# A two-layer graph network on eight cores: the degree chain column by column, the own degree and the first residual moved forward, the last products by halves, and a new plan of loads

## The chip, the cores and the metric

The program runs on the 8 cores of one Trainium2 chip. Every core runs the same instructions on its own rolled copy of the inputs and writes its own 512 columns of the result; nothing is exchanged between the cores. The metric is the device time of the slowest core, in microseconds (us). The profile shows one execution, and its page is that of the slowest core, core 1. Engines are named as in the profile: PE (TensorE matmul), DVE (VectorE), ACT (ScalarE), POOL (GpSimd) and SP (SyncE, which issues nearly all DMAs).

## The reference

```python
def _L0_gnn_ref(input, adj, weight, bias):
    a = adj + jnp.eye(n, dtype=adj.dtype)
    d = jax.lax.rsqrt(jnp.sum(a, axis=1))
    adj_norm = d[:, None] * a * d[None, :]
    support = input @ weight
    return adj_norm @ support + bias

def _L1_gnn_ref(z, dist_matrix, W, B):       # CUTOFF 1.0, MU 1.0, SIGMA 0.5
    msg = z @ W + B
    sens = jnp.exp(-(1.0 / r - 1.0 / mu) ** 2 / (2.0 * sigma * sigma))
    weights = jnp.where(dist_matrix < CUTOFF, sens, 0.0)
    return weights @ msg

h = jnp.maximum(_layernorm(x, axis=-1), 0.0)
x = x + _L0_gnn_ref(h, adj, L0_gnn_weight, L0_gnn_bias)
h = jnp.maximum(_layernorm(x, axis=-1), 0.0)
x = x + _L1_gnn_ref(h, adj, L1_gnn_W, L1_gnn_B)
```

x is 4096 x 128 and adj is 4096 x 4096, float32 (64 MB). A row's degree is its sum over all of adj's columns, and layer 0's product scales each source token by d, so no product over a source tile can start before that tile's whole row of adj has been read and summed.

## The kernel before

Each core computes layer 0 for all 4096 tokens, since layer 1 needs every token's message, and layer 1 for its own 512 tokens only. adj without the own rows is cut into cells of 256 x 256 (256 KB): cell (r, g) has target pair r (0 to 13) and source pair g (0 to 15). The own rows come as 8 pieces of 1 MB (`adj_own`), each for four source tiles.

**Steps.** Step s makes the products with source pair s. `order_of_products` writes PE's order out: for each s, seven *products* of two cells each, for the target slabs j = 0 to 6 (`cell_products`, L550 when the two cells lie at one stride in `store`, L555 when they are taken one by one), one *degree* item (`degree_sums`, L532) for step s + 1, placed ahead of slab j = `DEGREE_AT[s]`, and from step 7 on an *own* item (`own_pieces`, L569) as the first of a step. I number the degrees by the step that they are for: degree 9 is made within step 8. Degree 14, that of the own rows, is made by L526. After step 13 come the own item 14 (two pieces, of which the second needs degree 14's scaled support), and then for each slab n the two products of source pairs 14 and 15 and the residual (`finish`, L597), with layer 1's stages a few slabs behind.

**Degree to support.** For step s, DVE adds up row s of cells as its loads land (`sum_row`: L844, L847, L851, L861), folds it (L872, L877) and adds the part that came from earlier columns (L882). I call the end of L882 *fold s*. PE turns the sum into a column per tile (L532), and ACT runs a chain of small instructions on it (`scale_support`, L680 to L706): logarithm and exponential for a first inverse root, one Newton step, the product with the layer norm's factor, and the scaling of the support tile. Only then may step s's products begin. Each stage of the chain handles two columns (four for degree 14) and the next stage waits for the last of them.

**Bank 7.** Degrees and own products are both written to bank 7. A degree waits until DVE has added the last own product into `own_acc` (`add_own_products`, L977 or L980); for own items 7 to 12 that add stands right behind a fold in DVE's order.

**Loads.** SP issues everything in the order of `order_of_loads`. `place` gives each cell a slot in SBUF; a load waits until the slot's last product is done (`multiplied`) and its last sum (`summed`), and for the slots at the end until a row is folded (`row_folded`). Cells that can't stay are loaded a second time (`AGAIN`). Piece p of the own rows is loaded after row `OWN_LOAD[p]`.

**Edges.** Layer 1's weights are made in place, two tiles at a time: DVE masks (L907), ACT inverts in four passes (L717 to L722), DVE divides (L913), ACT takes the exponential (L726), each one step later than the one before. `EDGE_TILES` says how many tiles are begun in which step; 14 is the end of the steps, 15 and up the slabs of the end.

The planner's cost numbers (`CELL_TIME` and the like) choose slots; they are no measurements of this trace and are not used below.

## Time and profile before

| | us |
|---|---|
| median of 2 runs | 357.96 (357.64 to 358.28) |
| the profiled execution | 358.88 |
| its span, core 1 | 357.3 |
| spans of the other cores | 350.6 to 354.6 |
| PE busy on core 1 | 320.0 |
| DVE busy | 249.5 |
| ACT busy | 153.3 |
| read from HBM | 79.95 MB |

A busy share alone says little here: the DMAs fill the first third of the span, PE the rest, and DVE decides in between when rows are ready. PE's idle times, and what ended them, are the thing to read. The profiled execution is 0.92 us above the median.

### The profile page before, as it was taken

To read this page: it belongs to the slowest core of one execution; us is meant where nothing else is said; L and a number is where in the kernel's file an instruction comes from. 1 tells how busy PE (TensorE), PEld (TensorE's weight loads), DVE (VectorE), ACT (ScalarE), POOL (GpSimd) and SP (SyncE) were. 2 spreads that over 40 slices of the span, in tenths; PEclk is the share of its full clock that TensorE was granted. 3 is DMA by queue.
4 is the path that set the end of the run, shared out by engine and by line. 5 is a ranking of instruction groups with operands and counts; after the bars stand their busy time and mean duration, and the time that the engine had idled before them with its cause. 6 is when DMAs were issued, how large, how long until landed. Compare 5 with 4: busy or idle time off the path is not lost.

```text
span 357.3 us, 4664 instructions; the slowest of 8 cores (350.6 to 357.3 us)
## 1 busy us (share of the span) xinstructions
PE 320.0 (90%) x1132; PEld 193.7 (54%) x1132; DVE 249.5 (70%) x430; ACT 153.3 (43%) x352; POOL 2.8 (1%) x20
## 2 busy tenths in 40 slices
PE   4997396966979699999999999999998899899996
PEld 1876242634536464645463756567663566565652
DVE  0159978869696975838988999888702986884440
ACT  2232430120321023030318918999738648849500
POOL 3000000000000000000000000000000000000000
PEclk9999589996999699999999999999999999999999
DMA  6999999999999979899996837437998120000000
GB/s 159 343 327 337 348 333 336 328 343 344 328 320 336 303 254 305 282 277 305 316 345 154 309 116 238 159 135 216 294 313 323 38 55 29 31 1 1 2 0 30
DMA packets 20522, 80.52 MB, mean 225 GB/s; under 512 B 2192, under 2 KB 2704, under 8 KB 14864
## 3 DMA queue, kind: packets, MB, share of 16 engines
q1 hardware_dynamic: 19488, 79.18, 67.3%
q10 hardware_dynamic: 1008, 1.05, 1.6%
q8 instruction: 10, 0.16, 0.2%
q14 instruction: 16, 0.13, 0.2%
HBM read 79.95 MB, written 0.26 MB: 224 GB/s over the span
## 4 chain that ended last, share of the span: by engine, by line
PE 45%; DMA 25%; DVE 17%; issue 7%; ACT 3%; SPq 1%; DVEq 1%; ACTq 0%
DMA store<-adj_cells 23%; PE bank L550 15%; PE bank L555 11%; PE bank L630 6%; DVE row_part L851 4%; PE bank L569 4%; DVE store L907 2%; PE bank L487 2%; DVE store L946 2%; PE bank L502 2%; DVE row_part L861 2%; DMA store<-x_turned 2%; PE bank L620 1%; PE bank L495 1%; DVE store L942 1%
## 5 line engine op out<-in xcount | busy, mean ns | idle before, releaser
L550 PE MATMUL bank<-store,support 128*128 128x512 f32 x300 | 139.4, 604 | 6.4 <-DMA store<-adj_cells 5.3
L550 PEld LDWEIGHTS bank<-store,support 128*128 128x128 f32 x300 | 56.9, 194 | 66.8 <-issue 65.5
L555 PE MATMUL bank<-store,support 128*128 128x256 f32 x296 | 74.3, 402 | 13.8 <-DMA store<-adj_cells 8.7
L555 PEld LDWEIGHTS bank<-store,support 128*128 128x128 f32 x296 | 58.8, 201 | 31.6 <-issue 24.2
L851 DVE TENSOR_TENSOR row_part<-row_part,store 128x1024 f32<-128x1024 f32 x40 | 49.0, 1224 | 16.0 <-DMA store<-adj_cells 13.3
L680 ACT ACTIVATE degree<-bank 128x2 f32<-128x2 f32 (+1 forms) x15 | 2.5, 168 | 126.7 <-PE bank L532 121.8
L569 PE MATMUL bank<-store,support 128*128 128x512 f32 x64 | 28.9, 594 | 1.9 <-ACT support L706 1.5
L630 PE MATMUL bank<-store 128*128 128x512 f32 x64 | 28.5, 593 | 0.0
L913 DVE TENSOR_TENSOR store<-store 128x1024 f32<-128x1024 f32 x16 | 19.3, 1221 | 8.2 <-ACT store L722 8.1
L900 DVE TENSOR_TENSOR store<-store 128x256 f32<-128x256 f32 (+3 forms) x28 | 22.0, 787 | 2.9
L929 DVE TENSOR_TENSOR own_sum<-own_sum,store 128x512 f32<-128x512 f32 x30 | 20.7, 691 | 3.9 <-DMA store<-adj_own 1.5
L897 DVE TENSOR_TENSOR store<-store 128x256 f32<-128x256 f32 (+3 forms) x28 | 21.8, 780 | 2.0 <-DMA store<-adj_cells 2.0
L569 PEld LDWEIGHTS bank<-store,support 128*128 128x128 f32 x64 | 12.0, 190 | 16.5 <-issue 16.4
L907 DVE SCALAR_TENSOR_TENSOR store<-store 128x1024 f32<-128x1024 f32 x16 | 19.0, 1218 | 0.0
L630 PEld LDWEIGHTS bank<-store 128*128 128x128 f32 x64 | 11.7, 190 | 12.6 <-issue 12.6
L720 ACT ACTIVATE store<-store,tiny 128x1024 f32<-128x1024 f32 x16 | 18.2, 1135 | 0.0
L717 ACT ACTIVATE store<-store 128x1024 f32<-128x1024 f32 x16 | 16.8, 1047 | 2.5 <-issue 1.6
L722 ACT ACTIVATE store<-store 128x1024 f32<-128x1024 f32 x16 | 16.9, 1058 | 1.5
L718 ACT ACTIVATE store<-store 128x1024 f32<-128x1024 f32 x16 | 16.7, 1043 | 0.0
L487 PE MATMUL bank<-store,centre 128*128 128x512 f32 x16 | 12.0, 844 | 5.2 <-POOL from_rest_centred L806 4.4
L994 DVE COPY support<-bank 128x387 f32<-128x387 f32 (+1 forms) x11 | 5.7, 544 | 15.2 <-PE bank L502 15.1
L726 ACT ACTIVATE store<-store 128x1024 f32<-128x1024 f32 x16 | 16.1, 1041 | 0.0
(94 smaller groups left out, 300.5 us busy)
## 6 DMA issues: line engine op xcount, KB each, us to landing
store<-adj_cells SPq DMA_DIRECT2D x38, 1024.0 KB, 14.1
store<-adj_cells SPq DMA_DIRECT2D x46, 256.0 KB, 9.4
store<-adj_own SPq DMA_DIRECT2D x8, 1024.0 KB, 6.5
store<-adj_cells SPq DMA_DIRECT2D x10, 768.0 KB, 12.3
store<-adj_cells SPq DMA_DIRECT2D x14, 512.0 KB, 9.9
store<-x_turned SPq DMA_DIRECT2D x8, 256.0 KB, 6.9
store<-x_tiles SPq DMA_DIRECT2D x5, 256.0 KB, 2.7
store<-x_tiles ACTq DMA_DIRECT2D x3, 256.0 KB, 10.5
```

Source lines behind the costliest of these rows:

```text
L487: pe.matmul(bank[j % 2][:, :], centre[:, :], xt[j], start=True, stop=True).then_inc(centred, 1)
L550: last = pe.matmul(bank[j][:, :].rearrange("p (h w) -> p h w", w=W), support[:, k, 0:D], cut, start=first, stop=False, skip_group_check=True)
L555: last = pe.matmul(bank[j][:, half], support[:, k, 0:D], store[:, slot, a, :], start=first and n == 0, stop=False, skip_group_check=True)
L569: last = pe.matmul(bank[OTHER][:, :], support[:, k, 1:D + 1], own[:, k, :], start=k == pieces[0] * PIECE_K, stop=k == (pieces[-1] + 1) * P ...
L630: last = pe.matmul(bank[0][:, :], message[:, k, :], own[:, k, :], start=n == 0 and t == 0, stop=n == SLABS - 1 and t == SLAB_T - 1)
L720: act.activation(t, t, ACT.Ln, bias=tiny[:, :]).then_inc(edge_log, 1)
L851: add = dve.tensor_tensor(pair, pair, c[:, at:at + 2], ALU.add)
L897: dve.tensor_tensor(out, out, c[:, :, 0, :], ALU.add).then_inc(col_added, 1)
L900: dve.tensor_tensor(out, out, c[:, :, 1, :], ALU.add).then_inc(summed, 1)
L907: dve.scalar_tensor_tensor(edge_tiles(q), edge_tiles(q), 1.0, edge_tiles(q), ALU.is_lt, ALU.mult).then_inc(masked, 1)
L913: dve.tensor_tensor(edge_tiles(q), edge_tiles(q), recip[q % RECIPS], ALU.mult).then_inc(divided, 1)
L929: dve.tensor_tensor(own_sum[:, :], own_sum[:, :], own[:, k, :], ALU.add).then_inc(own_summed, 1)
```

## The change

1. ACT's chain signals every column by itself, and the next stage's column waits for just that one, instead of waiting for the stage's last column.
2. Degree 14 moves from slab 6 to slab 5 of step 13; `DEGREE_AT` is new for the other steps as well.
3. DVE adds the bias of the first slab and makes the first residual ahead of the last `own_acc` add and of `diag`.
4. The last four products of layer 1 are made by halves of 256 columns, the second half in another bank, and the result is added and stored by halves.
5. The tables are new: `AGAIN` (34 cells are loaded twice, not 32), `EDGE_TILES`, `HEADS`, `ROW0_FROM`, `ACC_EARLY`, and the planner's costs, from which the slots and the sizes of loads follow: 98 loads of cells in place of 108.

```diff
-AGAIN = {10: 1, 12: 1, 13: 2, STEPS: STEPS, STEPS + 1: STEPS}
+AGAIN = {12: 3, 13: 3, STEPS: STEPS, STEPS + 1: STEPS}
-EDGE_TILES = {8: 4, 9: 2, 10: 6, 11: 4, 12: 2, 13: 2, 14: 2, 16: 4, 17: 2, 19: 4}
+EDGE_TILES = {8: 2, 9: 2, 10: 4, 11: 6, 12: 4, 13: 4, 14: 2, 17: 4, 19: 4}
-DEGREE_AT = [2, 5, 4, 4, 5, 5, 6, 6, 6, 3, 4, 3, 2, 1]
+DEGREE_AT = [6, 3, 3, 2, 3, 4, 4, 5, 3, 4, 5, 3, 3, 5]
-ACC_EARLY = (5, 6, 7, 8, 9, 10, 11, 12,)
+ACC_EARLY = (6, 7, 8, 9, 10, 11, 13,)
...
-            if j == (DEGREE_AT[s] if s + 1 < STEPS else OTHER - 1):
+            if j == DEGREE_AT[s]:
...
+HALVES = (slice(0, OWN // 2), slice(OWN // 2, OWN))
-            sp.wait_ge(result_ready, 1)
-            sp.dma_start(out_d, result).then_inc(stored, 16)
-            sp.wait_ge(stored, 16)
+            for n, half in enumerate(HALVES):
+                sp.wait_ge(result_ready, n + 1)
+                sp.dma_start(out_d[:, half], result[:, half]).then_inc(stored, 16)
+            sp.wait_ge(stored, 2 * 16)
...
+            def last_products():
+                j = LAYER1_ORDER[SLABS - 1]
+                pe.wait_ge(message_ready, PLACE[j] + 1)
+                pe.wait_ge(weighed, ((j + 1) * SLAB_T - 1) // EDGE_T + 1)
+                for half, place_of in zip(HALVES, (bank[0], bank[3])):
+                    for t in range(SLAB_T):
+                        k = j * SLAB_T + t
+                        last = pe.matmul(place_of[:, half], message[:, k, :], own[:, k, half], start=place_of is bank[3] and t == 0,
+                                         stop=t == SLAB_T - 1, skip_group_check=True)
                     last.then_inc(layer1_done, 1)
...
                 for k in columns:
-                    last = act.activation(dprod[:, k], dseed[:, k], ACT.Copy, scale=degree[:, k])
-                last.then_inc(newton, 1)
-                act.wait_ge(newton, 3 * step + 1)
+                    act.activation(dprod[:, k], dseed[:, k], ACT.Copy, scale=degree[:, k]).then_inc(multiplied_up, 1)
+                act.wait_ge(halved, step + 1)
                 for k in columns:
-                    last = act.activation(dstep[:, k], dprod[:, k], ACT.Identity, scale=dhalf[:, k], bias=threehalves[:, :])
-                last.then_inc(newton, 1)
-                act.wait_ge(newton, 3 * step + 2)
+                    act.wait_ge(multiplied_up, k.stop)
+                    act.activation(dstep[:, k], dprod[:, k], ACT.Identity, scale=dhalf[:, k], bias=threehalves[:, :]).then_inc(stepped, 1)
...
-            for s in own_steps:
-                if s >= STEPS:
-                    add_own_products(s)
-            dve.wait_ge(scale_ready, STEPS + 1)
+            add_bias(0)
+            dve.wait_ge(inverse_ready, TILES)
             dve.tensor_tensor(droot[:, :], degree[:, :], dinv[:, :], ALU.mult).then_inc(eps_ready, 1)
             dve.tensor_scalar(epsdeg[:, :], degree[:, :], EPS, None, ALU.mult).then_inc(eps_ready, 1)
             dve.wait_ge(eps_ready, 2)
             dve.wait_ge(support_ready, STEPS + 1)
+            residual(0)
+            for s in own_steps:
+                if s >= STEPS:
+                    add_own_products(s)
...
+            dve.tensor_tensor(result[:, first], bank[0][:, first], x1_own[:, first], ALU.add).then_inc(result_ready, 1)
+            dve.tensor_tensor(x1_own[:, second], bank[0][:, second], x1_own[:, second], ALU.add).then_inc(x1_ready, 1)
+            dve.wait_ge(x1_ready, 2)
+            dve.wait_ge(layer1_done, 2)
+            dve.tensor_tensor(result[:, second], bank[3][:, second], x1_own[:, second], ALU.add).then_inc(result_ready, 1)
```

What the tables do to the order shows at three places. First PE in step 8, from own item 8 (L569) to own item 9. A product of two cells is two matmuls of 512 columns or four of 256; L532 with `row_sum` is degree 9. Before:

```order
L569 MATMUL bank<-store,support 128x512 x4
L550 MATMUL bank<-store,support 128x512 x6
L555 MATMUL bank<-store,support 128x256 x8
L550 MATMUL bank<-store,support 128x512 x2
L532 MATMUL bank<-ones,row_sum 128x1 x2
L550 MATMUL bank<-store,support 128x512 x2
L569 MATMUL bank<-store,support 128x512 x4
```

Now (L573 is L569, L554 is L550, L559 is L555 and L536 is L532 of before):

```order
L573 MATMUL bank<-store,support 128x512 x4
L554 MATMUL bank<-store,support 128x512 x6
L536 MATMUL bank<-ones,row_sum 128x1 x2
L559 MATMUL bank<-store,support 128x256 x8
L554 MATMUL bank<-store,support 128x512 x4
L573 MATMUL bank<-store,support 128x512 x4
```

Degree 9 stands behind three of step 8's seven products, where it stood behind six.

Second DVE between the sums of the own rows' first piece and fold 9, with the `own_acc` add behind the fold. Before:

```order
L926 TENSOR_TENSOR own_sum<-store 128x512
L929 TENSOR_TENSOR own_sum<-own_sum,store 128x512 x2
L907 SCALAR_TENSOR_TENSOR store<-store 128x1024 x2
L847 COPY row_part<-store 128x1024
L861 TENSOR_TENSOR row_part<-row_part,store 128x512 x2
L851 TENSOR_TENSOR row_part<-row_part,store 128x1024 x2
L872 TENSOR_TENSOR row_part<-row_part 128x512
L877 TENSOR_TENSOR row_sum<-row_part 128x256
L882 TENSOR_TENSOR row_sum<-row_sum,store 128x256
L980 TENSOR_TENSOR own_acc<-own_acc,bank 128x512
```

Now:

```order
L938 TENSOR_TENSOR own_sum<-store 128x512
L941 TENSOR_TENSOR own_sum<-own_sum,store 128x512 x2
L919 SCALAR_TENSOR_TENSOR store<-store 128x1024
L856 TENSOR_TENSOR row_part<-store 128x1024
L863 TENSOR_TENSOR row_part<-row_part,store 128x1024 x2
L884 TENSOR_TENSOR row_part<-row_part 128x512
L889 TENSOR_TENSOR row_sum<-row_part 128x256
L894 TENSOR_TENSOR row_sum<-row_sum,store 128x256
L998 TENSOR_TENSOR own_acc<-own_acc,bank 128x512
```

One mask (L907, now L919) has left this step, and row 9 arrives as loads of 4, 2 and 2 cells, not 3, 1, 2 and 2, so it is summed in three instructions, not five.

Third DVE at the end of the steps, around the first residual (L942 adds the bias, L946 to L954 make the residual). Before:

```order
L913 TENSOR_TENSOR store<-store 128x1024
L907 SCALAR_TENSOR_TENSOR store<-store 128x1024
L980 TENSOR_TENSOR own_acc<-own_acc,bank 128x512
L1024 TENSOR_TENSOR droot<-degree,dinv 128x32
L1025 TENSOR_SCALAR epsdeg<-degree 128x32
L1028 TENSOR_TENSOR row_part<-ident,dinv 128x512
L942 TENSOR_TENSOR store<-store,bias 128x512
L946 SCALAR_TENSOR_TENSOR store,token_sum<-store,droot,support 128x128 x4
L950 TENSOR_SCALAR token_mean<-token_sum 128x4
L954 TENSOR_TENSOR store<-store,token_mean 128x512
```

Now:

```order
L925 TENSOR_TENSOR store<-store 128x1024 x2
L919 SCALAR_TENSOR_TENSOR store<-store 128x1024
L954 TENSOR_TENSOR store<-store,bias 128x512
L1040 TENSOR_TENSOR droot<-degree,dinv 128x32
L1041 TENSOR_SCALAR epsdeg<-degree 128x32
L964 SCALAR_TENSOR_TENSOR store,token_sum<-store,droot,support 128x128 x4
L968 TENSOR_SCALAR token_mean<-token_sum 128x4
L972 TENSOR_TENSOR store<-store,token_mean 128x512
L998 TENSOR_TENSOR own_acc<-own_acc,bank 128x512
L1048 TENSOR_TENSOR row_part<-ident,dinv 128x512
```

The `own_acc` add, which waits for own item 14, has moved from ahead of the first residual to behind it.

## Rows read from the trace of the kernel before

**Rows 1.** The page: its first line, and TensorE's clock and the DMAs in 40 slices

```profile
span 357.3 us, 4664 instructions; the slowest of 8 cores (350.6 to 357.3 us)
...
PEclk9999589996999699999999999999999999999999
DMA  6999999999999979899996837437998120000000
```

**Rows 2.** Timeline of PE on core 1: start, length, instruction, idle before and its releaser

```profile
100.23 3.67 PE L550 MATMUL bank<-store,support 128*128 128x512 f32 x8 [1.93 <-DMA store<-adj_cells]
...
119.61 3.75 PE L555 MATMUL bank<-store,support 128*128 128x256 f32 x8 [3.21 <-DMA store<-adj_cells]
...
123.87 6.26 PE L550 MATMUL bank<-store,support 128*128 128x512 f32 x12
```

**Rows 3.** Timeline of PE on core 0

```profile
99.77 5.37 PE L550 MATMUL bank<-store,support 128*128 128x512 f32 x8 [2.71 <-DMA store<-adj_cells]
...
125.70 1.53 PE L550 MATMUL bank<-store,support 128*128 128x512 f32 x3 [0.59 <-ACT support L706]
```

**Rows 4.** Timeline of DVE on core 1: row 5's last sums and fold 5

```profile
116.05 2.55 DVE L851 TENSOR_TENSOR row_part<-row_part,store 128x1024 f32<-128x1024 f32 x2 [0.41 <-DMA store<-adj_cells]
...
120.17 0.42 DVE L882 TENSOR_TENSOR row_sum<-row_sum,store 128x256 f32<-128x256 f32 x1 [0.17 <-DVE row_sum L877]
```

**Rows 5.** Timeline of PE, then of SP, on core 1: up to own item 7

```profile
126.53 3.60 PE L550 MATMUL bank<-store,support 128*128 128x512 f32 x8
...
154.58 3.67 PE L569 MATMUL bank<-store,support 128*128 128x512 f32 x8 [0.37 <-DMA store<-adj_own]
...
147.14 0.33 SPq L469 DMA_DIRECT2D store<-adj_own  x1
```

**Rows 6.** Timeline of DVE, then of PE, on core 1: fold 9, degrees 9 and 10

```profile
173.13 2.35 DVE L907 SCALAR_TENSOR_TENSOR store<-store 128x1024 f32<-128x1024 f32 x2
...
181.90 0.43 DVE L882 TENSOR_TENSOR row_sum<-row_sum,store 128x256 f32<-128x256 f32 x1 [0.17 <-DVE row_sum L877]
182.25 0.68 DVE L980 TENSOR_TENSOR own_acc<-own_acc,bank 128x512 f32<-128x512 f32 x1
...
184.98 0.50 PE L532 MATMUL bank<-ones,row_sum 128*128 128x1 f32 x4
...
197.20 0.58 PE L532 MATMUL bank<-ones,row_sum 128*128 128x1 f32 x4 [1.31 <-DVE own_acc L980]
```

**Rows 7.** Timeline of PE, then of DVE, on core 1: end of the steps

```profile
262.74 0.95 PE L526 MATMUL bank<-ones,own_sum 128*128 128x1 f32 x8
...
270.46 3.67 PE L569 MATMUL bank<-store,support 128*128 128x512 f32 x8 [1.51 <-ACT support L706]
...
279.17 1.13 PE L597 MATMUL bank<-ident,store 128*128 128x128 f32 x8 [1.60 <-DVE store L954]
...
274.31 0.69 DVE L980 TENSOR_TENSOR own_acc<-own_acc,bank 128x512 f32<-128x512 f32 x1 [15.81 <-PE bank L569]
...
275.97 0.68 DVE L942 TENSOR_TENSOR store<-store,bias 128x512 f32<-128x512 f32 x1
```

**Rows 8.** Timeline of ACT on core 1: the chain of degree 14

```profile
263.78 0.17 ACT L680 ACTIVATE degree<-bank 128x4 f32<-128x4 f32 x1 [4.91 <-PE bank L526]
...
267.04 0.85 ACT L698 ACTIVATE dinv<-dstep,dseed 128x1 f32<-128x1 f32 x4
...
268.93 1.28 ACT L706 ACTIVATE support<-support,scale 128x129 f32<-128x129 f32 x4
```

**Rows 9.** The page, part 5: one ACT pass; timeline of the last slabs and the end

```profile
L717 ACT ACTIVATE store<-store 128x1024 f32<-128x1024 f32 x16 | 16.8, 1047 | 2.5 <-issue 1.6
...
306.44 1.02 PE L611 MATMUL bank<-share,store 128*128 128x1 f32 x8 [0.94 <-ACT store L746]
...
354.20 0.69 DVE L1045 TENSOR_TENSOR own_acc<-bank,row_part 128x512 f32<-128x512 f32 x1 [7.72 <-PE bank L630]
...
354.96 0.35 SPq L475 DMA_DIRECT2D out_turned<-own_acc  x1
```

More of the change, by code:

```diff
@@ L374, in graph_layers @@
             sem, ("var0_ready", "log0_ready", "seed0_ready", "newton0"))
[L375 to L376 removed]
+        summed, row_added, row_folded, col_added, degree_out, dlog_ready, dseed_ready, scale_ready, support_ready = map(
+            sem, ("summed", "row_added", "row_folded", "col_added", "degree_out", "dlog_ready", "dseed_ready", "scale_ready", "support_ready"))
+        halved, multiplied_up, stepped, inverse_ready = map(
+            sem, ("halved", "multiplied_up", "stepped", "inverse_ready"))
         own_summed, multiplied, own_multiplied, own_out = map(sem, ("own_summed", "multiplied", "own_multiplied", "own_out"))
@@ L629, in layer1 @@
                     pe.wait_ge(weighed, k // EDGE_T + 1)
-                    last = pe.matmul(bank[0][:, :], message[:, k, :], own[:, k, :], start=n == 0 and t == 0,
-                                     stop=n == SLABS - 1 and t == SLAB_T - 1)
-                if n == SLABS - 1:
+                    pe.matmul(bank[0][:, :], message[:, k, :], own[:, k, :], start=n == 0 and t == 0, stop=False,
+                              skip_group_check=True)
+            def last_products():
[7 more added lines that the diff above has]
+                                         stop=t == SLAB_T - 1, skip_group_check=True)
                     last.then_inc(layer1_done, 1)
@@ L655, in _ @@
             project1(SLABS - 1)
-            for n in range(SLABS - 3, SLABS):
+            for n in range(SLABS - 3, SLABS - 1):
                 layer1(n)
+            last_products()
         @block.scalar
@@ L934, in refine_rstd, with add_bias @@
                 refine(newton1, 4 * n, vseed[:, tiles], var[:, tiles], vtmp[:, tiles], rstd1[:, tiles])
-            def residual(n):
-                j, tokens = ORDER[n], xb[n % XB]
+            def add_bias(n):
                 if n == 0:
@@ L941, in residual @@
                 dve.wait_ge(xb_in[n % XB], 16 * (n // XB + 1))
+                tokens = xb[n % XB]
                 dve.tensor_tensor(tokens, tokens, bias[0][:, :].unsqueeze(1).to_broadcast([P, SLAB_T, D]), ALU.add).then_inc(biased, 1)
+            def residual(n):
+                j, tokens = ORDER[n], xb[n % XB]
+                if n:
+                    add_bias(n)
                 dve.wait_ge(biased, n + 1)
@@ L1032, in _ @@
                 for stage, lag in LAGS:
-                    if 0 <= n - lag < SLABS:
+                    if 0 <= n - lag < SLABS and (stage != residual or n - lag):
                         stage(n - lag)
@@ L1043, in _ @@
             dve.wait_ge(x1_ready, 1)
+            first, second = HALVES
             dve.wait_ge(layer1_done, 1)
-            dve.tensor_tensor(result, bank[0][:, :], x1_own, ALU.add).then_inc(result_ready, 1)
+            dve.tensor_tensor(result[:, first], bank[0][:, first], x1_own[:, first], ALU.add).then_inc(result_ready, 1)
[3 more added lines that the diff above has]
+            dve.tensor_tensor(result[:, second], bank[3][:, second], x1_own[:, second], ALU.add).then_inc(result_ready, 1)
     return nc
```

27 lines of the change are left out of this document (12 added, 15 removed).

## The prediction

> **What bounds the kernel now.** I start with the page's slices [rows 1]. The DMAs are full until about 120 us and then have room; TensorE's clock drops to half of its 2.4 GHz in four slices, the last of them near 120 us, and never after. So there are two regimes. Up to 120 us the cells' landings set the time: in the timeline of PE every long idle is ended by a DMA, the last one at 119.61 us after 3.21 us of waiting [rows 2]. Whatever PE gains ahead of that wait only makes it longer. Behind it PE works with few holes until the last matmul, so there the time is PE's work plus its holes, and I go through those: 0.37 us at own item 7 [rows 5], 1.31 at degree 10 [rows 6], 1.51 and 1.60 at the end of the steps [rows 7], 0.94 in the last slabs [rows 9], and a few of some 0.6 such as the one on core 0 that the chain of step 5 leaves [rows 3]. Then comes the end behind the last matmul.
>
> A product of two cells takes 1.72 us at full clock: two of them show as 3.60 us, of which 0.17 is the tail that overlaps the next [rows 5]. All places below are core 1's, since it is the slowest; the spans reach down to 350.6 [rows 1], so a stall that falls on core 1 alone matters and one that it is spared may fall on another.
>
> **Part 1: the start (ROW0_FROM, degrees 1 to 4).** It all lies ahead of the last wait for data. The bytes ahead of it are the same, and the DMAs have no free slice there [rows 1]. Worth nothing; what is late next is the data.
>
> **Part 2: the last wait for data.** I count the order of loads in cells, x included. Before, PE waits at 100.23 for cell 119 and at 119.61 for cell 143: 19.4 us for 24 cells, 0.81 each. Now the place is one product earlier: the third last pair of step 4 needs cell 141, and degree 5 stands ahead of it and needs row 5, which ends with cell 136 and no longer 139. Fold 5 ended at 120.59 [rows 4]; three cells earlier is 118.2. Degree 5 (0.4) and four products (6.9) then end at 125.5 if the clock stays up. Before, step 5 began at 128.25 (the second product of the row at 126.53 [rows 5]). But the clock will hardly stay up. On core 1 it was at half after the 3.21 us wait: 119.61 to 123.87 took 4.3 us in place of 2.1, and the next three products 6.26 in place of 5.3, together 3.1 lost [rows 2]. On core 0 a wait of 2.71 cost 5.37 against 3.60, or 1.8 [rows 3], while the 1.93 at 100.23 cost nothing: 3.67 for two products [rows 2]. PE now gets to the wait with eight products done after 100.23 and not nine, at 114 or, since degree 4 too has moved ahead of the product there, up to two later. It waits 2 to 4 us. I take core 0's 1.8, the row whose wait is nearest: 127.3, a gain of **1.0**; bounds are 2.8 (clock up) and -0.4 (3.1 again).
>
> **Part 3: steps 5 to 7.** The chain of step 6 now gets three products of cover, not two, so its hole of about 0.6 goes. It buys nothing. Own item 7 waits for its piece, issued at 147.14 and needed at 154.58 [rows 5], and the issue waits for row 7's sum, whose loads wait for products of step 5 in both plans alike. From 128.25 to 154.58 are 26.3 us; PE's work there is 14 products and two degrees, 24.8. The 1.5 us stay, as one wait for the piece. **0**; if row 7 were summed sooner, up to 0.6.
>
> **Part 4: degrees 8 to 10.** Degree 9 moves three products (5.2 us) forward: PE would be there at 184.98 - 5.2 = 179.8 [rows 6]. Is DVE? Fold 9 ended at 182.33. One mask less (two took 2.35, so 1.15) and row 9 in three instructions of 1.3 us and not five (5.0) save 2.2: fold 9 at about 180.1. And a degree needs bank 7: behind fold 9 comes the `own_acc` add (0.68), which is what degree 10 waited for, 1.0 us behind its fold [rows 6]. So degree 9 can run at 181.1 and PE waits 1.3 us, with own item 9's four products queued behind. In return degree 10, now behind one product more, has its row early, and its 1.31 go. DVE's work from fold to fold then sums to 13 and 14.5 us for folds 10 and 11 against PE's step of 15.8 (own item 3.4, seven products, a degree), so DVE falls no further behind. Step 7's hole of 0.4 (PE waited for a load) goes, a similar one appears at degree 8, one product earlier. I take **0.2**, between 1.7 (no wait at degree 9) and -2.
>
> **Part 5: steps 10 to 13.** ACT's edge passes take about 1.0 us each [rows 9], an inversion of two tiles four of them. In steps 11 and 12 it has 9 and 13 such passes, before 14 and 9. The chains of degrees 12 and 13 queue behind them and had some 2 us to spare; together ACT has one pass less, so the cover holds. The two cells more of reloads fall where the DMAs have room [rows 1]. **0**, down to -1.5 if degree 13's chain comes late.
>
> **Part 6: the end of the steps.** Degree 14 stands two products ahead of own item 14, not one: 1.72 us more cover for a hole of 1.51 [rows 7]. ACT must be free for it: it had waited 4.91 [rows 8]; 1.7 of that go with the earlier degree, about 3 with the two inversions that step 13 has in place of one, so it is free just in time. The chain by columns shortens itself: four `dinv` instructions last 0.85 but the next stage starts 0.95 after them at best [rows 8], four such steps and one longer give about 0.5. That is the reserve here, and nothing elsewhere, where three or more products cover 4 us. The first residual began at 275.97, behind the add at 274.31 that waited 15.81 us for PE, and PE waited 1.60 for it [rows 7]. Now its bias (0.7) is done ahead, and it starts with the support, near 266 to 268, while PE has the second own piece and two products (6.9 us) to do. Late next is the product itself. Both holes go: **3.1**; at least 1.6 if ACT is late.
>
> **Part 7: the last slabs.** The edges of time 16 are gone and the inversions at 17 with them, so the hole of 0.94, where PE waited for ACT [rows 9], goes. But the tiles of time 13 are four now: behind the last chain ACT has eleven passes and not six, is busy until about 277, and then has six more between the first slab (done about 275) and the second. The second slab's squares come about 1 us late, and DVE's divide behind them costs perhaps 0.5 more. **-0.5**; bounds +0.9 and -2.
>
> **Part 8: the end.** From the last add at 354.20 to the span's end are 3.1 us. Half an add saves some 0.3 [rows 9]. The matmuls stream as many columns as before, and their order gives the first half 1.7 us of lead. The store went out at 354.96 and the span ends at 357.3, 2.3 us later [rows 1, 9]. The first half's store is under way when the second is issued, and I take 0.1 for the smaller one, nearest to no gain because no row shows a smaller store. **0.4**, from 0 to 1.4.
>
> The Trainium skill ("DMA: Bandwidth & Descriptors", in the section on the anatomy of one DMA) puts a DMA at a fixed 2.0 us, mostly the receipt of the last byte, plus bytes over 436 GB/s. It speaks against a gain from the halved store: by it, as an estimate, the second store keeps its 2 us, the halves save 0.15 and the sum below stays as it is, where a price by bytes alone would save 1.1 and make the sum 5.2. No row here shows a smaller store.
>
> **The sum.** 1.0 + 0 + 0.2 + 0 + 3.1 - 0.5 + 0.4 = 4.2 us. The profiled execution would come to 358.88 - 4.2 = 354.7, and the median, which lies 0.92 below it, to 357.96 - 4.2 = **353.8 us**, 1.2% less.
>
> **Rivals.** First, *the clock again*: on some core the last wait is 3 us or more and 3.1 are lost, so part 2 gives -0.4. For it: the wait's two ends, 118.2 and 114 to 116. Against: core 0 began step 5 at 125.70, 2.6 us ahead of core 1 [rows 3, 5], so such a loss is not the rule at this place. 357.96 - 2.8 = 355.2.
>
> Second, *ACT is the late one*: the edge passes moved into step 13 and the first slabs keep the chain of degree 14 waiting, so that the step doesn't bring what it is moved for. For it: nearly no slack in part 6. The 1.51 stay and part 7 costs 1 more: 357.96 - 4.2 + 2.5 = 356.3.
>
> Third, *slower than before*: degree 9 comes too early for DVE. If row 9's loads or the own sums come late and fold 9 ends at 182.3 as before, PE waits 3.5 us at degree 9, and after waits like that the clock was at half [rows 2, 3], 3.1 more. With part 2 at -0.4 that is 6.6 + 0.4 against 3.1, 0.4 and the 1.7 of holes that go: 359.8. It decides from about 2.5 us of wait at degree 9, where the clock joins in.
>
> Fourth, *better*: the clock stays up at the last data wait (2.8) and degree 9 finds its row (1.7): 357.96 - 7.5 = 350.5.
>
> **How the numbers follow.** My forecast 0.52, clock 0.18, ACT 0.12, slower 0.06, better 0.12. The range leaves out the lower half of the fourth and the third: **350.6 to 358.0**. Two per cent, about what a measurement of this kernel tells from no change, is 7.2 us, so faster means under 350.8 and slower over 365.1. Only the fourth reaches the first: 0.08. For the second two of the bad cases would have to meet: 0.03. Within: 0.89.
>
> **What the profile of the changed kernel would show.** The last PE wait on a DMA before 120 us replaced by one on DVE or data at about 118, and how long the matmuls behind it are; step 5 at 127.3; own item 7 still waiting for its piece, a bit over 1 us; degree 9 waiting 1 to 1.5 us on the `own_acc` add and degree 10 not at all; no hole at own item 14 and none at the first residual; a hole of about 1 us for ACT at the second slab's L615 (L611 of before). I'd be wrong if waits for loads appear in steps 8 to 13, where I saw none coming, or if the slowest core is one that gains none of part 2.

## Result and profile after

The changed kernel takes 359.18 us (median of 28 runs, 356.32 to 360.76), the one before 357.75 (27 runs). The ratio is 1.0038, with a 95% interval from 1.0020 to 1.0055. I had forecast 353.8 us, so the gain of 4.2 us isn't there, and the time lies above the range.

The page is that of core 7 now. Its head, with TensorE's clock and the DMAs in 40 slices:

```profile
span 357.3 us, 4711 instructions; the slowest of 8 cores (348.9 to 357.3 us)
...
PEclk9998798797889998999989999999999999999999
DMA  7999999999999999896989908399992120000000
```

Both profiled executions have a span of 357.3 us, and the cores lie further apart: 8.4 us, where it was 6.7 [rows 1]. The timeline of PE on core 7 shows where it waits from degree 5 (L536) on; the bracket is the idle time before the instruction and what ended it.

```profile
117.52 0.58 PE L536 MATMUL bank<-ones,row_sum 128*128 128x1 f32 x4 [0.46 <-DVE row_sum L894]
...
131.18 1.97 PE L559 MATMUL bank<-store,support 128*128 128x256 f32 x8 [0.92 <-DMA store<-adj_cells]
134.66 0.58 PE L536 MATMUL bank<-ones,row_sum 128*128 128x1 f32 x4 [1.52 <-DVE row_sum L894]
...
154.51 3.60 PE L573 MATMUL bank<-store,support 128*128 128x512 f32 x8
...
167.30 0.58 PE L536 MATMUL bank<-ones,row_sum 128*128 128x1 f32 x4 [0.58 <-DVE own_acc L995]
...
182.71 0.58 PE L536 MATMUL bank<-ones,row_sum 128*128 128x1 f32 x4 [2.30 <-DVE own_acc L998]
183.15 5.39 PE L559 MATMUL bank<-store,support 128*128 128x256 f32 x16
...
202.11 0.50 PE L536 MATMUL bank<-ones,row_sum 128*128 128x1 f32 x4
...
249.21 0.58 PE L536 MATMUL bank<-ones,row_sum 128*128 128x1 f32 x4 [0.86 <-DVE own_acc L998]
...
269.55 7.03 PE L573 MATMUL bank<-store,support 128*128 128x512 f32 x16
276.42 3.60 PE L554 MATMUL bank<-store,support 128*128 128x512 f32 x8
279.85 1.05 PE L601 MATMUL bank<-ident,store 128*128 128x128 f32 x8
```

Where core 1 of the kernel before waits 3.21 us at 119.61 [rows 2], this core waits 0.46; but cores 2 and 4 now wait 2.41 and 1.73 us at the same degree. The holes at own item 14 and at the first residual [rows 7] are gone: the last three rows follow one another. Degree 10 (202.11) no longer waits [rows 6]. In their place stand new waits, nearly all at L536, a degree: 6, 8, 9 and 13 on this core, 7 on others. And the two products behind degree 9 take 5.39 us, which are 3.6 at full clock.

One core misleads here, so the table has, for all cores, when the first product of two cells of a step starts (behind the own item where the step has one; 14 is the first product with source pair 14, behind the last own items). Mean over the eight cores of the profiled execution, in us; the last two kernels are experiments told of below:

| kernel | step 5 | 6 | 7 | 8 | 9 | 10 | 12 | 14 | span, mean | span, slowest |
|---|---|---|---|---|---|---|---|---|---|---|
| before | 125.2 | 138.9 | 155.1 | 171.4 | 187.3 | 204.0 | 235.9 | 270.0 | 353.4 | 357.3 |
| changed | 125.3 | 140.2 | 157.3 | 173.7 | 191.2 | 207.1 | 239.0 | 272.0 | 352.9 | 357.3 |
| e1_code | 125.3 | 138.9 | 156.1 | 172.4 | 188.3 | 205.5 | 237.3 | 269.6 | 350.1 | 353.2 |
| e13_best | 125.1 | 138.2 | 154.7 | 171.3 | 187.2 | 203.2 | 235.0 | 267.3 | 347.9 | 350.1 |

Step 5 starts at the same time in all of them. The changed kernel then loses 1.2 us in step 5, 0.8 in step 6 and 1.6 in step 8 against the one before, wins 0.8 in step 9, and wins 1.1 and 2.5 in the last two columns' stretches (steps 12 and 13 with the own items, and everything behind). Each row is one execution: changed, e4_acc12 and e12_deg9 have the same plan up to step 7 and start it at 157.3, 157.4 and 156.5, so differences under 1 us between two rows say little.

The mean and the slowest core part ways. Over all the executions on record the mean span of the eight cores is 352.8 us in the changed kernel and 353.5 to 354.5 in the one before (four sets of executions), but the slowest and the fastest core lie 9.7 us apart on average, where they lay 5.5 to 5.8. In e1_code the two numbers are 349.9 and 6.5, in e5_late_acc 351.1 and 5.1. So the new plan costs the average core some 3 us, and the slowest one more, since its waits fall unevenly: at degree 9 three cores wait 1.95 to 2.30 us, two 0.6 and three not at all. The time that counts is that of the slowest.

### The profile page after: what moved, and what is told of

Read it like the earlier page. It is cut to its first block, busy times and chain, and to the rows that moved or that the text cites. A ratio compares the mean times of both kernels' runs of the same rounds, so it can differ in the third digit from the quotient of the medians.

```text
span 357.3 us, 4711 instructions; the slowest of 8 cores (348.9 to 357.3 us)
## 1 busy us (share of the span) xinstructions
PE 322.1 (90%) x1140; PEld 194.7 (54%) x1140; DVE 248.1 (69%) x423; ACT 147.9 (41%) x352; POOL 2.8 (1%) x20
## 4 chain that ended last, share of the span: by engine, by line
PE 41%; DMA 30%; DVE 11%; issue 7%; ACT 7%; SPq 3%; DVEq 0%; ACTq 0%
DMA store<-adj_cells 29%; PE bank L554 14%; PE bank L559 6%; PE bank L634 5%; DVE row_part L863 4%; PE bank L573 3%; PE bank L491 3%; PE bank L506 2%; SPq L468 2%; PE bank L499 2%; ACT store L732 2%; ACT store L729 1%; PE bank L624 1%; DVE store L919 1%; ACT store L738 1%
## 5 line engine op out<-in xcount | busy, mean ns | idle before, releaser
L554 PE MATMUL bank<-store,support 128*128 128x512 f32 x300 | 144.5, 628 | 7.2 <-DMA store<-adj_cells 5.7
L554 PEld LDWEIGHTS bank<-store,support 128*128 128x128 f32 x300 | 59.1, 202 | 72.7 <-issue 72.0
L559 PE MATMUL bank<-store,support 128*128 128x256 f32 x296 | 72.0, 394 | 5.2 <-ACT support L718 4.3
L559 PEld LDWEIGHTS bank<-store,support 128*128 128x128 f32 x296 | 58.1, 198 | 22.7 <-issue 15.5
L573 PE MATMUL bank<-store,support 128*128 128x512 f32 x64 | 28.7, 593 | 0.2 <-DMA store<-adj_own 0.2
L634 PE MATMUL bank<-store 128*128 128x512 f32 x56 | 25.2, 595 | 0.0
L912 DVE TENSOR_TENSOR store<-store 128x1024 f32<-128x1024 f32 (+3 forms) x25 | 21.6, 862 | 2.6
L909 DVE TENSOR_TENSOR store<-store 128x1024 f32<-128x1024 f32 (+3 forms) x25 | 21.4, 855 | 2.1 <-DMA store<-adj_cells 2.1
L536 PE MATMUL bank<-ones,row_sum 128*128 128x1 f32 x56 | 8.3, 252 | 15.0 <-DVE row_sum L894 9.3
L573 PEld LDWEIGHTS bank<-store,support 128*128 128x128 f32 x64 | 12.1, 190 | 14.5 <-issue 14.4
L536 PEld LDWEIGHTS bank<-ones,row_sum 128*128 128x128 f32 x56 | 8.6, 208 | 20.8 <-issue 20.6
L856 DVE TENSOR_TENSOR row_part<-store 128x1024 f32<-128x1024 f32 x10 | 12.2, 1220 | 11.0 <-DMA store<-adj_cells 11.0
L919 DVE SCALAR_TENSOR_TENSOR store<-store 128x1024 f32<-128x1024 f32 x16 | 18.9, 1217 | 0.0
L729 ACT ACTIVATE store<-store 128x1024 f32<-128x1024 f32 x16 | 16.7, 1045 | 2.7 <-PE bank L559 1.5
L734 ACT ACTIVATE store<-store 128x1024 f32<-128x1024 f32 x16 | 16.9, 1057 | 1.7 <-ACT store L732 0.4
L730 ACT ACTIVATE store<-store 128x1024 f32<-128x1024 f32 x16 | 16.7, 1043 | 0.0
L634 PEld LDWEIGHTS bank<-store 128*128 128x128 f32 x56 | 10.2, 190 | 10.9 <-issue 10.9
## 6 DMA issues: line engine op xcount, KB each, us to landing
store<-adj_cells SPq DMA_DIRECT2D x8, 768.0 KB, 10.5
```

The source lines that it names most:

```text
L554: last = pe.matmul(bank[j][:, :].rearrange("p (h w) -> p h w", w=W), support[:, k, 0:D], cut, start=first, stop=False, skip_group_check=True)
L559: last = pe.matmul(bank[j][:, half], support[:, k, 0:D], store[:, slot, a, :], start=first and n == 0, stop=False, skip_group_check=True)
L573: last = pe.matmul(bank[OTHER][:, :], support[:, k, 1:D + 1], own[:, k, :], start=k == pieces[0] * PIECE_K, stop=k == (pieces[-1] + 1) * P ...
L634: pe.matmul(bank[0][:, :], message[:, k, :], own[:, k, :], start=n == 0 and t == 0, stop=False, skip_group_check=True)
L729: act.activation(t, edge_tiles(q), ACT.Square).then_inc(edge_squared, 1)
L909: dve.tensor_tensor(out, out, c[:, :, 0, :], ALU.add).then_inc(col_added, 1)
```

## The experiments

The intervals are 95% of the ratio to the kernel before, whose median was 357.75 us beside the changed kernel and 358.1 to 358.8 beside the experiments; 0.001 is 0.36 us.

| kernel | what it is | us | ratio | interval |
|---|---|---|---|---|
| changed | | 359.18 | 1.0038 | 1.0020 to 1.0055 |
| e1_code | new code, old tables | 354.88 | 0.9881 | 0.9836 to 0.9925 |
| e2_tables | old code, new tables | 363.85 | 1.0134 | 1.0089 to 1.0180 |
| e3_late | changed, degrees 6, 8, 9 later | 357.79 | 0.9975 | 0.9946 to 1.0005 |
| e4_acc12 | changed, item 12's add early | 358.31 | 0.9980 | 0.9955 to 1.0005 |
| e5_late_acc | e3 and e4 together | 355.14 | 0.9894 | 0.9862 to 0.9926 |
| e6_loads | e1 with the new loads | 369.03 | 1.0282 | 1.0245 to 1.0319 |
| e7_edges | e1 with the new edges | 353.18 | 0.9831 | 0.9799 to 0.9863 |
| e8_degrees | e1 with the new degrees | 365.13 | 1.0174 | 1.0135 to 1.0213 |
| e9_chain | before, edits 1 and 2 | 356.69 | 0.9969 | 0.9954 to 0.9984 |
| e10_residual | before, edit 3 | 355.41 | 0.9937 | 0.9911 to 0.9963 |
| e11_deg6 | changed, degree 6 later | 358.25 | 1.0024 | 0.9998 to 1.0051 |
| e12_deg9 | changed, degree 9 later | 357.58 | 0.9988 | 0.9960 to 1.0016 |
| e13_best | e7, degree 10 later | 351.87 | 0.9822 | 0.9788 to 0.9856 |
| e14_old_edges | e5 with the old edges | 356.06 | 0.9937 | 0.9907 to 0.9968 |
| e15_deg7 | e5, degree 7 later | 353.60 | 0.9877 | 0.9837 to 0.9916 |

### Code or tables

The changed file with the table lines of before, and the file of before with the new ones:

```diff
-DEGREE_AT = [6, 3, 3, 2, 3, 4, 4, 5, 3, 4, 5, 3, 3, 5]
+DEGREE_AT = [2, 5, 4, 4, 5, 5, 6, 6, 6, 3, 4, 3, 2, 5]
...
-ACC_EARLY = (6, 7, 8, 9, 10, 11, 13,)
+ACC_EARLY = (5, 6, 7, 8, 9, 10, 11, 12,)
```

> The four edits of the code with the tables and the planner's numbers of before; only degree 14 stands at slab 5 of step 13, as in the changed kernel. Theory (the edits of the code gain, the new plan of loads and degrees gives it back): the holes of 1.51 and 1.60 us at the end of the steps go and the tail is 0.6 shorter, so 3.5 to 4.5 us under the kernel before, about 353.9. Step 5 still starts at about 128, and degree 9 has no wait. Rival (the gains at the end of the steps are given back by something the edits themselves bring, such as ACT's more waits per column): within 1 us of the kernel before, 357 to 358.5.

> The tables and the planner's numbers of the changed kernel with the code of before; degree 14 stays at slab 6. Theory (the plan gives back what the code gains): the waits at degrees 6, 8, 9 and 13 and the half clock behind them are there, and the holes at own item 14 and at the first residual are back, so 4 to 5 us above the changed kernel and about 5 above the one before, 362 to 364. Rival (the plan alone is worth nothing and the loss is in the code): within 1 us of the kernel before.

The code is worth 4.3 us (2.7 to 5.9 by the interval), the tables cost 4.8 (3.2 to 6.5). Their sum, 0.5, agrees with the changed kernel's 1.4 within these intervals. The first theory holds, and with it, in sum, what the prediction said of the edits themselves (3.5 us in its parts 6 and 8). Step 5 did not start at about 128, as expected: the mean is 125.3, the latest core 126.9. The slowest core of e2_tables (core 3) has all the waits together, in PE's timeline: at a cell, at degrees 6, 9 and 12, and the two old holes at the end (L532 is a degree, L569 own item 14, L597 the residual).

```profile
132.50 1.97 PE L555 MATMUL bank<-store,support 128*128 128x256 f32 x8 [1.79 <-DMA store<-adj_cells]
135.56 0.58 PE L532 MATMUL bank<-ones,row_sum 128*128 128x1 f32 x4 [1.09 <-DVE row_sum L882]
...
184.40 0.58 PE L532 MATMUL bank<-ones,row_sum 128*128 128x1 f32 x4 [2.37 <-DVE own_acc L980]
...
233.86 0.58 PE L532 MATMUL bank<-ones,row_sum 128*128 128x1 f32 x4 [1.46 <-DVE own_acc L980]
...
276.70 3.67 PE L569 MATMUL bank<-store,support 128*128 128x512 f32 x8 [1.26 <-ACT support L706]
...
285.41 1.13 PE L597 MATMUL bank<-ident,store 128*128 128x128 f32 x8 [1.61 <-DVE store L954]
```

### The degrees' places and the add for item 12

The degrees are moved in the finished order, so that slots and loads stay those of the changed kernel. The number is the step and the slab ahead of which its degree item now stands.

```diff
-    return loads, work, slot_of, [n + 1 for n in use], holder
+    return loads, late_degrees(work, {5: 5, 7: 6, 8: 6}), slot_of, [n + 1 for n in use], holder
```

> The changed kernel and its loads and slots, with degrees 6, 8 and 9 one, one and three products later in PE's order (at slabs 5, 6 and 6 as before). Theory (these three stand too early for DVE; the waits of 1.5, 0.6 and 2.3 us and the half clock behind them are the loss): 3 to 5 us under the changed kernel, 354 to 356, with waits under 0.7 us at degrees 6, 8 and 9. Rival (DVE and the loads are behind as a whole in steps 5 to 9, and a wait taken from one degree shows at the next degree, load or own item): within 1 us of the changed kernel, with as much idle time of PE between 125 and 185 us.

```diff
-ACC_EARLY = (6, 7, 8, 9, 10, 11, 13,)
+ACC_EARLY = (6, 7, 8, 9, 10, 11, 12, 13,)
```

> The changed kernel with own item 12 back among those whose product is added right behind the fold, ahead of the own sums of step 13. Theory (degree 13 waits 0.9 to 1.4 us for that add and for nothing else): the wait goes and 0.9 to 1.4 us are saved against the changed kernel. Rival (PE has room behind, ACT or the end of the steps takes it up): no difference, within 0.4 us.

> The two mends of the changed kernel together: degrees 6, 8 and 9 at slabs 5, 6 and 6, and own item 12's product added right behind the fold. Alone they measured 0.9975 and 0.9980 of the kernel before, where the changed kernel is at 1.0038. Theory (two separate waits in a row on PE, in the stretch that PE bounds): they add up, 4.4 us under the changed kernel, about 0.992 of the kernel before. Rival (the room is taken by the next wait for a load or an own piece): no better than either alone, 0.997.

Against the changed kernel e3 saves 2.3 us (3 to 5 expected) and e4 saves 2.1 (0.9 to 1.4 expected), each with about 1.2 us of uncertainty; both edits together save 5.2, give or take 1.3. So within the noise the two add up. Why e3 alone gives less than expected is seen on its slowest core, 6. Here is PE, then DVE: degree 13 waits behind four sums of the own rows (L952) for the add behind them (L1009), and the two matmul groups that follow show half clock.

```profile
247.83 0.99 PE L547 MATMUL bank<-ones,row_sum 128*128 128x1 f32 x4 [3.12 <-DVE own_acc L1009]
248.68 3.76 PE L565 MATMUL bank<-store,support 128*128 128x512 f32 x4
```

```profile
243.46 0.43 DVE L905 TENSOR_TENSOR row_sum<-row_sum,store 128x256 f32<-128x256 f32 x1 [0.17 <-DVE row_sum L900]
243.80 3.08 DVE L952 TENSOR_TENSOR own_sum<-own_sum,store 128x512 f32<-128x512 f32 x4
246.80 0.68 DVE L1009 TENSOR_TENSOR own_acc<-own_acc,bank 128x512 f32<-128x512 f32 x1
```

The row was folded at 243.9; degree 13 could have run at 244.6 with the add right behind the fold. One number is missing from a table, and it costs 3 us on this core. In e4 and e5 no core waits at degree 13. There is a second reason: in e3 all eight cores wait 0.9 to 2.0 us at degree 7, and step 7 starts at 157.3 in the mean, as in the changed kernel. What the later degree 6 wins is gone again one step on.

Then single degrees, `{5: 5}` and `{8: 6}`:

> The changed kernel with degree 6 alone one product later (slab 5 of step 5). Theory (this one wait of 1.5 us with the half clock behind it is a loss of its own): 1.5 to 3 us under the changed kernel, ratio to the kernel before 0.996 to 1.000. Rival (what is won at degree 6 is lost at own item 7 or degree 7, since their loads and DVE's sums set the time there): within 0.5 us of the changed kernel, 1.002 to 1.005.

> The changed kernel with degree 9 alone three products later (slab 6 of step 8). Theory (its wait of 2.3 us and the half clock of up to 1.8 behind it are a loss of their own): 2 to 3.5 us under the changed kernel, ratio to the kernel before 0.994 to 0.998. Rival (DVE stays behind and degree 13's or an own item's wait takes it up): within 0.5 us of the changed kernel.

Degree 9 is worth 1.8 us, a little under what I expected; degree 6 alone 0.5, where 1.5 to 3 were expected, which can't be told from nothing, so there the rival holds: what is won at degree 6 is waited for at degrees 7, 9 and 13 (core 1 of e11_deg6).

```profile
146.13 0.58 PE L547 MATMUL bank<-ones,row_sum 128*128 128x1 f32 x4 [1.92 <-DVE row_sum L905]
...
179.39 0.60 PE L547 MATMUL bank<-ones,row_sum 128*128 128x1 f32 x4 [2.19 <-DVE own_acc L1009]
...
246.75 0.58 PE L547 MATMUL bank<-ones,row_sum 128*128 128x1 f32 x4 [1.72 <-DVE own_acc L1009]
```

### Which table

Each of these is e1_code with one set of table lines of the changed kernel: `AGAIN`, `HEADS`, `ROW0_FROM` and the planner's costs; `EDGE_TILES`; `DEGREE_AT` and `ACC_EARLY`.

> The new code with the tables of before, and of the new ones only those that set the loads (AGAIN, HEADS, ROW0_FROM and the planner's costs); degrees, own_acc adds and edges as before. Theory A (the order of loads is the loss: row 6's last cells land at 131 and not 129, DVE has more column sums between folds): 0.997 to 1.001 of the kernel before, 3 to 4 us over the new code with all tables of before. Theory B (the loads are innocent, the degrees' places make the waits): within 1 us of the new code with the tables of before, 0.986 to 0.991.

> The new code with the tables of before, but the new DEGREE_AT and ACC_EARLY (the slots are planned again from them, the order of rows and columns is that of before). Theory B (the degrees stand too early for DVE): waits of 1 us and more at degrees 6, 9 and 13 and the half clock behind them, 3 to 5 us over the new code with all tables of before, 0.997 to 1.002. Theory A (it is the loads): within 1 us of it, 0.986 to 0.991.

> The new code with the tables of before, but the new EDGE_TILES. I put 0.5 us on what the edges move at the end and nothing in the steps. Theory (edges are off PE's path): within 1 us of the new code with all tables of before, 0.985 to 0.991. Rival (ACT's passes in steps 11 to 13 and the first slabs keep a chain or the second slab waiting): 1.5 to 2.5 us over it.

Both theories on loads and degrees missed by far: 14.4 and 10.5 us over e1_code, where all the tables together cost 4.8. The two tables were made for each other, and half of such a plan is worse than either whole plan. With the new loads and the old degrees PE waits three times for data (e6_loads, core 0):

```profile
106.27 3.54 PE L559 MATMUL bank<-store,support 128*128 128x256 f32 x8 [8.93 <-DMA store<-adj_cells]
128.21 6.23 PE L554 MATMUL bank<-store,support 128*128 128x512 f32 x8 [5.92 <-DMA store<-adj_cells]
...
168.98 6.32 PE L573 MATMUL bank<-store,support 128*128 128x512 f32 x8 [5.24 <-DMA store<-adj_own]
```

These two say nothing on how the 4.8 us divide; for that only edits that leave slots and loads alone are of use, as in e3 to e5. The edges are such an edit, and they are a gain: 1.8 us by the ratios, where at most 1 was expected, though the two intervals overlap a little.

### The edits of the code one by one

> The kernel before with edits 1 and 2 alone (ACT's chain column by column, degree 14 at slab 5 of step 13). Theory (the sum's part 6 by its terms): the hole of 1.51 us at own item 14 goes, the one of 1.60 at the first residual stays or grows by little, so 1.5 us under the kernel before, ratio 0.996. If the shorter chain (3.2 for 4.0 us) also helps in the steps, where support stands 0.1 us ahead of its use at steps 5 and 6: up to 2.5 us. Rival (the first residual waits for own item 14's add all the same, and takes up what is won): no change.

> The kernel before with edit 3 alone (bias and first residual ahead of the last own_acc add and of diag). Theory: the hole of 1.60 us at the first residual goes and nothing else changes, 1.6 us under the kernel before, ratio 0.9955. Rival (own item 14 waits for own_acc or the second residual comes late in its place): less than 0.5 us.

1.1 us and 2.3 us, where the sum had 1.5 and 1.6. The holes go and stay as expected, here in the slowest cores of both (1 of e9_chain, 2 of e10_residual):

```profile
275.61 1.13 PE L599 MATMUL bank<-ident,store 128*128 128x128 f32 x8 [1.60 <-DVE store L953]
```

```profile
126.89 1.96 PE L550 MATMUL bank<-store,support 128*128 128x512 f32 x4 [0.59 <-ACT support L706]
...
271.35 3.67 PE L569 MATMUL bank<-store,support 128*128 128x512 f32 x8 [1.51 <-ACT support L706]
```

The 0.59 at the start of step 5 is the chain's, and core 2 has another at step 6; e9_chain's core 1 has neither, and e9_chain isn't faster than the end of the steps alone would make it. It fits that what goes ahead of a wait for data buys nothing: core 1 of e9_chain waits 1.49 us for its own piece 7.

### The best version, and what is left

> The new code with the tables of before and the new EDGE_TILES (0.983 of the kernel before), and degree 10 one product later (slab 4 of step 9). Theory: the last wait behind 150 us on its slowest core, 1.49 us at degree 10, goes; some cores don't have it, so 0.5 to 1.5 us less, 0.979 to 0.982. Rival (the slowest core then is one that had no such wait, or the next degree waits): no difference, 0.983.

> The changed kernel with degrees 6, 8 and 9 later and item 12's add early (0.9894 of the kernel before), and the EDGE_TILES of before; the loads and slots are the same. Theory (the new edges relieve DVE by one mask ahead of fold 9 and the last slabs of ACT's passes): 1 to 2 us slower than that kernel, 0.992 to 0.995. Rival (edges were a gain only by chance of that comparison; part 7 of the prediction charged them 0.5): 0.988 to 0.990.

> The changed kernel with degrees 6, 7, 8 and 9 later (slabs 5, 5, 6, 6) and item 12's add early. Theory (degree 7's wait of 0.7 to 2.5 us and the half clock behind it separate it from the best so far): 1.5 to 2.5 us faster than the same kernel with degree 7 in its place, 0.983 to 0.985. Rival (the new order of loads keeps row 7 and own piece 7 late as such): the wait reappears at own item 7 or at a load, no better than 0.989.

e13_best is the fastest, 1.8% under the kernel before (1.4 to 2.1). Against e7_edges it is 0.3 us, where 0.5 to 1.5 were expected, and the intervals don't tell it from none; the hole of 1.49 us at degree 10 is gone, and the slowest core now is one with a late own piece:

```profile
133.47 1.95 PE L565 MATMUL bank<-store,support 128*128 128x512 f32 x4 [0.84 <-DMA store<-adj_cells]
169.95 3.67 PE L584 MATMUL bank<-store,support 128*128 128x512 f32 x8 [1.73 <-DMA store<-adj_own]
```

The old edges on e5_late_acc cost 1.5 us, in line with the 1.8 above. In e14_old_edges PE waits for `own_acc` at degree 12 and for ACT in the last slabs (core 7); in e5_late_acc no core waits at degree 12.

```profile
229.81 0.87 PE L547 MATMUL bank<-ones,row_sum 128*128 128x1 f32 x4 [2.00 <-DVE own_acc L1009]
305.16 1.02 PE L626 MATMUL bank<-share,store 128*128 128x1 f32 x8 [0.81 <-ACT store L769]
```

e15_deg7 gives 0.6 us, less than the 1.5 to 2.5 expected and within the noise; the wait of 2.49 at degree 7 is gone, and on its slowest core waits of up to 1.14 us for loads and own pieces stand in its place. So of the 2 us between the best of the new plan (0.9877) and the best of the old one (0.9822) most may lie in the loads, but the intervals overlap and that stays open.

## Why the prediction was wrong

**The step that failed is the pricing of the degrees' new places (parts 3, 4 and 5): 0, 0.2 and 0 us of gain.** Measured, the places of degrees 6, 8 and 9 and item 12's add cost 5.2 us, give or take 1.3 (e5_late_acc against the changed kernel), of the 5.6 that lie between the forecast gain of 4.2 and the measured loss of 1.4. Taken singly, item 12's add is 2.1 of them and degree 9 is 1.8; degree 6's 0.5 is within the noise.

*Part 3 looked at the wrong side of degree 6.* It saw three products of cover behind the degree and not that the row must be there one product earlier. On core 1 before, fold 6 ended at 132.7 and degree 6 ran at 136.9, 4.2 us of lead less 1.7 for the product. That seems enough, but most of it is again core 1's clock loss: in the mean of the eight cores fold 6 ended at 132.3 and degree 6 ran at 134.3, so the lead was 2.0, and 0.3 behind the move. And row 6 now comes later: fold 6 ends at 133.2 in the mean and at 134.5 on core 7, where DVE waits for its cells, 1.94 us at 127.51:

```profile
127.51 2.56 DVE L863 TENSOR_TENSOR row_part<-row_part,store 128x1024 f32<-128x1024 f32 x2 [1.94 <-DMA store<-adj_cells]
...
134.09 0.43 DVE L894 TENSOR_TENSOR row_sum<-row_sum,store 128x256 f32<-128x256 f32 x1 [0.17 <-DVE row_sum L889]
```

The table by stretches of 8 us shows how: from 112 to 120 us the DMAs bring 277 GB/s on this core (the row below; busy time of PE, PEld, DVE, ACT and POOL with the number of instructions, clock, DMA share, GB/s).

```profile
112.00:120.00 8.00, 7.54 (x33) 5.68 (x32) 6.42 (x9) 1.44 (x8) 0.00 (x0) 1.00 0.96 277
```

The five cores that wait at degree 6 (1, 3, 5, 6 and 7) have 219 to 277 GB/s in this stretch, the three that don't 329 to 372; before, all eight had 285 to 348. I had counted the cells ahead of row 5 and taken those of row 6 as unchanged. That loads there wait for slots that step 4 still holds is what the plan says; it wasn't tried by itself. The 1.5 us that I let stand as a wait at own item 7 didn't appear (154.51 above, no bracket), and before it was 0.37 there and no more [rows 5]: PE came later to it. In the mean of the cores step 7 began 2.2 us later than before. How much of that is degree 6's place stays open: e1_code, with the old places, has 1.0 of it.

*Part 4 had the mechanism, and on the slow cores half the size.* Degree 9 waits for fold and `own_acc` add, as said, and degree 10 doesn't. I put fold 9 at 180.1 and the wait at 1.3; on core 7 it was 181.8 and 2.30. Row 9's three sums waited 1.75, 0.46 and 0.28 us for cells, of which two rows show:

```profile
175.34 1.23 DVE L856 TENSOR_TENSOR row_part<-store 128x1024 f32<-128x1024 f32 x1 [1.75 <-DMA store<-adj_cells]
177.03 1.23 DVE L863 TENSOR_TENSOR row_part<-row_part,store 128x1024 f32<-128x1024 f32 x1 [0.46 <-DMA store<-adj_cells]
...
181.67 0.68 DVE L998 TENSOR_TENSOR own_acc<-own_acc,bank 128x512 f32<-128x512 f32 x1
```

Counting instructions gave DVE's work, and the work wasn't the limit; my bound of -2 for this part was meant for that and was the better number. With the half clock behind it this is my third rival, *slower than before*, in place and mechanism; it stood at 0.06. Its price was another: 6.6 us, with a decision point of 2.5 us of wait, while three cores have 1.95 to 2.30 and the half clock on two of them, and 1.8 us is what e12_deg9 wins. That its 359.8 lies near the measured 359.18 is luck, since item 12's add isn't in it.

*Part 5 overlooked a table.* `ACC_EARLY` lost item 12. I listed the change, quoted the diff and then looked only at ACT for degree 13. The chains of degrees 12 and 13 did stay hidden; the add costs 2.1 us (e4_acc12).

**Part 2 was read off one core.** This is the second term that failed: 1.0 forecast, none measured. The 1.0 us seem to have come threefold on the slowest core (step 5 at 124.93, before 128.25), but the table of all cores shows 125.2 and 125.3. What I took for the time that the last wait for data sets was in good part core 1's own clock loss. The rows of core 0 [rows 3], 2.6 us ahead, stood in the text as an argument for a rival's chance, not as what they were: the mean case.

Part 1, worth nothing, stands by the same table, in which the four kernels meet again at step 5 whatever they did before it.

**Part 6 was right in size**: 3.1 us forecast, 3.4 measured as the sum of e9_chain and e10_residual (1.1 and 2.3, each uncertain by some 0.5 to 0.9). ACT was in time for degree 14: its first instruction had waited 1.79 us for PE, where it had been 4.91 [rows 8], so there was a reserve of 1.79 us beside the chain's. The chain by columns saves 0.75 us with two columns and about 1.1 with four (5.4 from the degree's last matmul to the last support on core 7, 6.5 before), more than the 0.5 of the text.

```profile
266.26 0.17 ACT L695 ACTIVATE degree<-bank 128x4 f32<-128x4 f32 x1 [1.79 <-PE bank L530]
...
270.33 1.27 ACT L718 ACTIVATE support<-support,scale 128x129 f32<-128x129 f32 x4
```

**Part 7 had the wrong sign**: -0.5, and e14_old_edges against e5_late_acc gives +1.5, e7_edges against e1_code +1.8, both with all that the edges do in the steps; what the last slabs alone are worth wasn't measured. The hole of about 1 us that I expected at the second slab's L615 is 0.20 us; the old 0.94 for ACT is gone, and a hole for DVE at L624 that was 0.19 before is 0.55.

```profile
290.65 1.02 PE L615 MATMUL bank<-share,store 128*128 128x1 f32 x8 [0.20 <-ACT store L758]
...
315.24 1.13 PE L624 MATMUL bank<-weight,store 128*128 128x128 f32 x8 [0.55 <-DVE var L979]
```

**Part 8**: 0.4 forecast, 0.6 measured as the time from PE's last matmul to the span's end, 3.2 before and 2.6 after on core 7. The last half of the add, which takes 0.42 us where the whole took 0.69 [rows 9], and the stores (number, KB each, median us from issue to landing):

```profile
354.83 0.42 DVE L1070 TENSOR_TENSOR own_acc<-bank,row_part 128x256 f32<-128x256 f32 x1 [0.97 <-PE bank L645]
```

```profile
out_turned<-own_acc SPq DMA_DIRECT2D x2, 128.0 KB, 1.7
```

From issue to landing the store of 256 KB took 2.08 us before and the last half takes 1.71 (2.1 and 1.7 in this view), 0.37 less. A price by bytes alone would have halved it; that rival is refuted, and most of a store's time here doesn't go with its bytes.

The Trainium skill ("DMA: Bandwidth & Descriptors", section "Anatomy of one DMA — SWDGE (gpsimd) path") has a fixed 2.0 us plus bytes at 436 GB/s for a DMA issued by way of GpSimd; by it, as an estimate, 128 KB fewer are 0.30 us (the 0.15 of the prediction was a slip). The trace is near it in the difference, 0.37, but not in the fixed part: these stores are issued by SP, and a half takes 1.71 us with its bytes, so the measurement decides.

## What to carry to other kernels

When an item that needs another engine's result is moved forward, subtract from its lead not only the move but ask for each feeder (the loads' landings, the sums, the add that frees its bank) when it will be there in the new plan; counted instructions bound only the engine, and here the data and one forgotten add were late. Tables that a planner ties together can't be tested one at a time: vary what leaves slots and loads as they are. And before a term is read from the slowest core, look at the same place on all of them; an event that only that core has (3.1 us of clock here) may stand on another core next time. In the 23 executions of the kernel before beside e1_code each of the eight cores was the slowest at least once. Look at how far the cores lie apart as well: waits that fall on some cores only widen that, and the slowest core pays.

## What the runs showed of the hardware

Waits of about the same length cost more or less by what the clock does behind them. Two products, which are 16 rows of 256 columns in the trace (x16), take 3.62 us at full clock (core 7 of the changed kernel at 113.44, granted clock 1.00). Behind degree 9 of the changed kernel they took 3.70 on core 2 and 5.28 on core 4, after waits of 1.95 and 2.24 us:

```profile
182.95 0.58 PE L536 MATMUL bank<-ones,row_sum 128*128 128x1 f32 x4 [1.95 <-DVE own_acc L998]
183.39 3.70 PE L559 MATMUL bank<-store,support 128*128 128x256 f32 x16
```

```profile
181.29 0.68 PE L536 MATMUL bank<-ones,row_sum 128*128 128x1 f32 x4 [2.24 <-DVE own_acc L998]
181.82 5.28 PE L559 MATMUL bank<-store,support 128*128 128x256 f32 x16
```

But on core 2 of e4_acc12 a wait of only 1.46 us was enough:

```profile
183.17 0.58 PE L536 MATMUL bank<-ones,row_sum 128*128 128x1 f32 x4 [1.46 <-DVE own_acc L998]
183.61 5.39 PE L559 MATMUL bank<-store,support 128*128 128x256 f32 x16
```

and on core 4 of e3_late one of 2.10 at degree 13 was not: the two products behind it took 3.68. So in these runs the length alone doesn't decide, and such a wait is priced with two ends: its length, and up to 1.8 us more. That may be part of how one core comes out 8 us behind another in the same execution with the same program; no run separates it.
